# An unused buffer of 640 bytes a row ahead of x in a gated mixture-of-experts block

## The chip, the core and the metric

The kernel runs on one core of a Trainium2 chip. The metric is the device time of one execution in microseconds, median of three runs. A core has five engines that run their own instruction streams and meet at semaphores: TensorE (PE, matmuls; its weight loads are listed apart as PEld), VectorE (DVE), ScalarE (ACT), GpSimd (POOL) and SyncE (SP, which here issues DMAs). SBUF holds 128 rows (partitions); a buffer's address is the byte at which it starts in every row.

## What is computed

x has the shape 32 x 128 x 128. The first half adds a position-wise product with one of 32 matrices, chosen by an index, and the second half a shared expert and 15 routed experts, of which the three likeliest count:

```python
def _L0_xattn_ref(x, layer_idx, weight):
    w = weight[layer_idx]
    return jnp.einsum('bsd,sod->bso', x, w)

def _L0_ffn_ref(x, router_W, router_b, sW1, sb1, sW2, sb2, eW1, eb1, eW2, eb2):
    xt = x.reshape(n, d)
    shared = jax.nn.relu(xt @ sW1 + sb1) @ sW2 + sb2
    probs = jax.nn.softmax((xt @ router_W + router_b) / T, axis=-1)
    top_p, top_i = jax.lax.top_k(probs, K)
    cw = jnp.zeros((n, E)).at[jnp.arange(n)[:, None], top_i].set(top_p)
    h = jax.nn.relu(jnp.einsum('nd,edh->neh', xt, eW1) + eb1)
    ye = jnp.einsum('neh,ehd->ned', h, eW2) + eb2
    return (shared + jnp.einsum('ned,ne->nd', ye, cw)).reshape(b, l, d)

x = x + jnp.tanh(g_xattn[0]) * _L0_xattn_ref(_layernorm(x), itok_S_0_31, ctx_1024)
x = x + jnp.tanh(g_ffn[0]) * _L0_ffn_ref(_layernorm(x), ...)
```

## The kernel before

The 4096 tokens are worked through in 8 chunks of 512 (TOK), each of 16 positions times 32 batches. Every engine's program is written out by hand in the order in which it is to run; no scheduler moves anything. In each chunk TensorE runs 16 steps (u = 0 to 15, one for each expert, the shared one first). A step has six matmuls with 128 x 128 weights and a stream of 512 columns, in float32r:

- `first(c, u)`, lines 615 to 617: the first layer, three products into a bank z, `w1_hi` by `x2_hi`, `w1_hi` by `x2_lo`, `w1_lo` by `x2_hi`. Every float32 operand has been split into a high part and a rest (hi and lo).
- `second(c, u - 5)`, lines 645 to 647: the second layer of the expert five steps back, `w2_hi` by `t_hi`, `w2_lo` by `t_hi`, `w2_hi` by `t_lo`, all summed in `y_bank`.

With 8 chunks these make 762 matmuls on the six lines (the first two steps of the first chunk have lines of their own). Between them stand short matmuls for the other chunks in flight: transposes (`xn`, `xn2`, `gates_tok`, `y_sb`), the router (lines 572 and 574, in which `x2_hi` and `x2_lo` are the weights) and the position-wise product (line 533).

DVE makes t from z (line 1197, relu times gate), ACT makes `t_hi` (line 911), and POOL or DVE make `t_lo` (lines 442 and 1206). SP issues the DMAs in one queue: loads of x, a gather of 16 matrices from `ctxT` into `ctx_of_pos` for each chunk (line 291), the gates to DRAM and back, spread over all rows, into `gates_all` (line 308), and the output (line 274). At the start `gates_all` holds the raw matrices (`ctx_raw`) and part of `x_sb` the raw `w1`.

Buffers are placed in SBUF one after another, in the order in which they are declared. What the change concerns is where they start (bytes in a row, before the change):

```
w1_hi 33920    w1_lo 42112    w2_hi 50304    w2_lo 58496    w2_raw 66688    selector 78784
x_sb 78848     xn2 97280      ctx_of_pos0 101376
x2_hi0 117760  x2_hi1 119808  x2_lo0 121856  x2_lo1 123904
gates_tok 129280              gates_all 139520
t_hi0 186624 (t_hi1 to t_hi7 each 2048 on)   t_lo0 203008 (t_lo1 to t_lo7 each 2048 on)
y_sb 219392    out_sb0 221440 out_sb1 223488
```

A step's weights are 512 bytes a row, so those of expert u start 512 times u further on, and a stream of 512 columns is 2048 bytes a row. TensorE loads the weights of the next matmul while the stream of the present one runs.

Of the kernel before, what the change touches and what calls it, by code (L numbers as in the profile page):

```python
# [15 lines left out]
def gated_moe_block(nc, x, itok, ctx_w, g_xattn, g_ffn, router_W, router_b, sW1, sb1, sW2, sb2,  # L16
# [14 lines left out]
    P = 128  # L31
# [74 lines left out]
    with ctx:  # L106
        def sb(name, shape, dt=F32):
            return ctx.enter_context(nc.sbuf_tensor(name, shape, dt))
# [21 lines left out]
        b1T, neg_b1T = sb("b1T", [P, NE]), sb("neg_b1T", [P, NE])  # L130
        off_blocks = sb("off_blocks", [P, 3, BLOCK])
        selector = sb("selector", [PARTS_ROWS, NE], F32R)

        NTILE = NCHUNK * TILES
        x_sb = sb("x_sb", [P, NTILE, D])
# [1217 lines left out]
```

## Time and profile before

| | us |
|---|---|
| median of 3 runs | 248.69 |
| lowest and highest run | 248.46, 248.98 |
| the profiled execution | 246.72 |
| its span, first to last instruction | 244.9 |
| TensorE busy in the span | 234.6 |
| VectorE, GpSimd, ScalarE busy | 185.7, 161.1, 139.8 |

The profile is of one execution, and its rows add up to its own 244.9 us. A matmul's row gives its start, and a length that goes on while the next one already streams; how fast TensorE works is therefore read from start to start, and not from the lengths.

### The profile page before, as it was taken

Reading aid. Unit: us, or ns where it says so; the run is one execution under the profiler, and the core shown is the slowest. Engines: PE = TensorE matmul, PEld = TensorE weight load, DVE = VectorE, ACT = ScalarE, POOL = GpSimd, SP = SyncE. Lnnn points to the kernel's source line nnn. Section 1 sums busy time; section 2 is a strip of 40 time slices with the busy share of each in tenths; the row PEclk is TensorE's granted clock in tenths of the full one; section 3 lists DMA queues with packets and bytes.
Section 4 is the critical chain, followed back from the end, with each engine's and each line's share of the span. In section 5 each row is a group of like instructions: output and inputs, shape, how many; then the busy total and the mean of one; then the engine's idle time right before and its main releaser. Section 6 shows DMA issues by size and latency. Waiting matters only on the chain.

```text
span 244.9 us, 4806 instructions
## 1 busy us (share of the span) xinstructions
PE 234.6 (96%) x1343; PEld 187.3 (76%) x1343; DVE 185.7 (76%) x528; ACT 139.8 (57%) x268; POOL 161.1 (66%) x178
## 2 busy tenths in 40 slices
PE   7879999899999999999999999999999999999993
PEld 7737688578878878788778887888878878887881
DVE  3678798987889499977897689967897698745561
ACT  1486857466846873469427762579346645554431
POOL 3223857688985947596748866696459764897740
PEclk9999999999999999999999999999999999999999
DMA  6993497439773699459715952395017801880101
GB/s 191 287 312 109 123 375 224 129 95 351 225 245 88 172 388 313 115 192 385 242 55 181 415 186 63 97 388 212 3 48 289 349 7 49 276 367 0 46 1 43
DMA packets 30684, 46.74 MB, mean 191 GB/s; under 512 B 4393, under 2 KB 23114, under 8 KB 28610
## 3 DMA queue, kind: packets, MB, share of 16 engines
q1 hardware_dynamic: 30080, 46.17, 56.1%
q10 hardware_dynamic: 578, 0.26, 0.5%
q8 instruction: 11, 0.18, 0.3%
q14 instruction: 15, 0.12, 0.2%
HBM read 36.73 MB, written 2.34 MB: 160 GB/s over the span
## 4 chain that ended last, share of the span: by engine, by line
PE 70%; SPq 10%; DVE 7%; issue 4%; ACT 3%; DMA 2%; POOL 2%; DVEq 0%; POOLq 0%; ACTq 0%
PE z L615 9%; PE y_bank L647 9%; PE y_bank L645 9%; PE y_bank L646 9%; PE z L617 9%; PE z L616 9%; SPq L291 8%; PE y_bank L711 2%; PE att_bank L533 2%; DMA gates_all<-gates_scratch 2%; DVE t_all L1197 2%; PE att_bank L591 1%; PE flip_bank L495 1%; PE small_bank L677 1%; PE flip_bank L553 1%
## 5 line engine op out<-in xcount | busy, mean ns | idle before, releaser
L442 POOL TENSOR_TENSOR t_lo<-t_all,t_hi 128x512 fp32r<-128x512 f32 x97 | 127.0, 1320 | 49.0 <-ACT t_hi L911 48.4
L911 ACT ACTIVATE t_hi<-t_all 128x512 fp32r<-128x512 f32 x128 | 79.0, 627 | 73.4 <-DVE t_all L1197 71.9
L1197 DVE SCALAR_TENSOR_TENSOR t_all<-z,neg_b1T,gates_all 128x512 f32<-128x512 f32 x120 | 87.6, 744 | 24.5 <-PE z L617 15.0
L615 PE MATMUL z<-x_hi,w_hi 128*128 128x512 f32 x126 | 53.0, 421 | 0.2 <-ACT t_all L901 0.2
L647 PE MATMUL y_bank<-t_lo,w_hi 128*128 128x512 f32 x128 | 50.6, 395 | 0.0
L645 PE MATMUL y_bank<-t_hi,w_hi 128*128 128x512 f32 x128 | 50.5, 395 | 0.0
L646 PE MATMUL y_bank<-t_hi,w_lo 128*128 128x512 f32 x128 | 50.5, 395 | 0.0
L617 PE MATMUL z<-x_hi,w_lo 128*128 128x512 f32 x126 | 49.8, 395 | 0.0
L616 PE MATMUL z<-x_lo,w_hi 128*128 128x512 f32 x126 | 49.6, 393 | 0.0
L1206 DVE TENSOR_TENSOR t_lo<-t_all,t_hi 128x512 fp32r<-128x512 f32 x31 | 26.7, 861 | 9.1 <-ACT t_hi L911 9.1
L645 PEld LDWEIGHTS y_bank<-t_hi,w_hi 128*128 128x128 f32 x128 | 24.1, 188 | 5.8 <-ACT gates_all L886 0.4
L646 PEld LDWEIGHTS y_bank<-t_hi,w_lo 128*128 128x128 f32 x128 | 24.1, 188 | 5.7
L647 PEld LDWEIGHTS y_bank<-t_lo,w_hi 128*128 128x128 f32 x128 | 24.1, 188 | 5.6
L615 PEld LDWEIGHTS z<-x_hi,w_hi 128*128 128x128 f32 x126 | 23.8, 189 | 5.9 <-issue 1.8
L617 PEld LDWEIGHTS z<-x_hi,w_lo 128*128 128x128 f32 x126 | 23.7, 188 | 5.6
L616 PEld LDWEIGHTS z<-x_lo,w_hi 128*128 128x128 f32 x126 | 23.8, 189 | 3.9
L821 ACT ACTIVATE xn<-x_sb,shift,rstd 128x128 f32<-128x128 f32 x28 | 12.2, 484 | 6.0 <-POOL shift L423 5.8
L809 ACT ACTIVATE xn<-x_sb,shift,rstd 128x128 f32<-128x128 f32 x28 | 12.1, 483 | 1.4 <-POOL shift L403 1.4
L1110 DVE TENSOR_TENSOR x_lo<-flip_bank,x_hi 128x512 fp32r<-128x512 f32 x7 | 4.8, 691 | 5.8 <-ACT x_hi L850 5.8
L396 POOL TENSOR_TENSOR rstd<-var_eps,minus_half 128x4 f32<-128x4 f32 x8 | 8.7, 1082 | 0.7
L1024 DVE BATCH_NORM_STATS2 bn<-x_sb 128x6 f32<-128x128 f32 x32 | 6.9, 279 | 2.0 <-DMA x_sb<-in_x 2.0
L711 PE MATMUL y_bank<-ident 128*128 128x128 f32 x29 | 6.3, 397 | 1.5 <-POOL ident L376 1.5
(165 smaller groups left out, 267.0 us busy)
## 6 DMA issues: line engine op xcount, KB each, us to landing
gates_all<-gates_scratch SPq DMA_DIRECT2D x16, 1024.0 KB, 7.2
ctx_of_pos<-ctxT SPq DMA_DIRECT2D x112, 64.0 KB, 2.4
gates_all<-gates_scratch SPq DMA_DIRECT2D x14, 512.0 KB, 5.0
gates_all<-gates_scratch SPq DMA_DIRECT2D x8, 768.0 KB, 8.6
x_sb<-in_x SPq DMA_DIRECT2D x30, 64.0 KB, 2.1
out_dram<-out_sb SPq DMA_DIRECT2D x28, 64.0 KB, 1.7
gates_all<-in_ctx SPq DMA_DIRECT2D x3, 512.0 KB, 6.3
gates_all<-in_ctx SPq DMA_DIRECT2D x2, 256.0 KB, 7.8
```

Of the source, the lines that this page charges most:

```text
L291: sp.dma_start(ctx_of_pos[c % 2][:, n, :], ctxT[:, bass.ds(at[n - own[0]], 1), :].rearrange("p a o -> p (a o)"))\
L442: pool.tensor_tensor(t_lo[n][:, :], t[n], t_hi[n][:, :].bitcast(F32), ALU.subtract).then_inc(t_lo_made_pool, 1)
L615: nc.tensor.matmul(zu, w1_hi[:, u, :], x2_hi[p][:, :], start=True, stop=False)
L616: nc.tensor.matmul(zu, w1_hi[:, u, :], x2_lo[p][:, :], start=False, stop=False)
L617: nc.tensor.matmul(zu, w1_lo[:, u, :], x2_hi[p][:, :], start=False, stop=True).then_inc(z_done, 1)
L645: nc.tensor.matmul(y_bank[:, :], w2_hi[:, u, :], t_hi[n][:, :], start=c == 0 and u == 0, stop=False)
L646: nc.tensor.matmul(y_bank[:, :], w2_lo[:, u, :], t_hi[n][:, :], start=False, stop=False)
L647: mm = nc.tensor.matmul(y_bank[:, :], w2_hi[:, u, :], t_lo[n][:, :], start=False, stop=ends)
L821: last = nc.scalar.activation(xn2[:, i, :], x_sb[:, c * TILES + i, :], ACT.Identity, bias=shift2[:, i:i + 1], scale=rstd2[:, i:i + 1])
L911: nc.scalar.activation(t_hi[n][:, :], t[n], ACT.Copy).then_inc(t_hi_made, 1)
L1197: nc.vector.scalar_tensor_tensor(t[n], z[u % Z_BANKS][:, :], neg_b1T[:, u:u + 1], gates_all[:, u - 1, :], ALU.max, ALU.mult).then_inc(t_re ...
L1206: nc.vector.tensor_tensor(t_lo[n][:, :], t[n], t_hi[n][:, :].bitcast(F32), ALU.subtract).then_inc(t_lo_made_dve, 1)
```

## The change

One buffer of 160 float32 values a row (640 bytes) is declared between `selector` and `x_sb`. Nothing reads or writes it. `x_sb` and everything declared after it start 640 bytes further on; the weights, `ctxT`, `ident` and all else declared ahead stay where they were.

```diff
         off_blocks = sb("off_blocks", [P, 3, BLOCK])
         selector = sb("selector", [PARTS_ROWS, NE], F32R)
+
+
+        sb("spacer", [P, 160])
 
         NTILE = NCHUNK * TILES
         x_sb = sb("x_sb", [P, NTILE, D])
```

The instructions of all five engines, their order and their waits are the same in both kernels; only their source lines stand 3 higher. In numbers, x2_hi0 goes from 117760 to 118400, t_hi0 from 186624 to 187264, gates_all from 139520 to 140160 and x_sb from 78848 to 79488.

## Rows read from the trace of the kernel before

**Rows 1.** The page, part 1: busy us, share of the span, instructions.
```profile
span 244.9 us, 4806 instructions
PE 234.6 (96%) x1343; PEld 187.3 (76%) x1343; DVE 185.7 (76%) x528; ACT 139.8 (57%) x268; POOL 161.1 (66%) x178
```
**Rows 2.** The page, part 2: TensorE in 40 slices, in tenths, and its granted clock.
```profile
PE   7879999899999999999999999999999999999993
...
PEclk9999999999999999999999999999999999999999
```
**Rows 3.** Windows: length, busy us (and count) of each engine, clock, DMA share, GB/s.
```profile
94.00:120.00 26.00, 25.99 (x153) 20.89 (x152) 21.53 (x56) 15.46 (x31) 18.86 (x19) 1.00 0.77 249
120.00:146.00 26.00, 26.00 (x152) 20.86 (x151) 21.53 (x59) 15.68 (x31) 18.58 (x20) 1.00 0.58 204
```
**Rows 4.** The page, part 5: groups by line, count, busy us, mean ns, idle before.
```profile
L615 PE MATMUL z<-x_hi,w_hi 128*128 128x512 f32 x126 | 53.0, 421 | 0.2 <-ACT t_all L901 0.2
L647 PE MATMUL y_bank<-t_lo,w_hi 128*128 128x512 f32 x128 | 50.6, 395 | 0.0
```
**Rows 5.** TensorE's timeline, last 16 us: start, length, line; first and last rows.
```profile
223.98 0.39 PE L616 MATMUL z<-x_lo,w_hi 128*128 128x512 f32 x1
...
236.06 0.40 PE L647 MATMUL y_bank<-t_lo,w_hi 128*128 128x512 f32 x1
...
239.54 0.40 PE L647 MATMUL y_bank<-t_lo,w_hi 128*128 128x512 f32 x1
```
**Rows 6.** TensorE's timeline: the shortest pitch, and one of the longest.
```profile
92.69 0.39 PE L646 MATMUL y_bank<-t_hi,w_lo 128*128 128x512 f32 x1
92.91 0.40 PE L647 MATMUL y_bank<-t_lo,w_hi 128*128 128x512 f32 x1
...
95.67 0.40 PE L645 MATMUL y_bank<-t_hi,w_hi 128*128 128x512 f32 x1
95.92 0.40 PE L646 MATMUL y_bank<-t_hi,w_lo 128*128 128x512 f32 x1
```
**Rows 7.** TensorE's timeline where y_sb, then gates_tok, is loaded under the t_lo stream.
```profile
94.31 0.39 PE L647 MATMUL y_bank<-t_lo,w_hi 128*128 128x512 f32 x1
94.54 0.60 PE L677 MATMUL small_bank<-ident,y_sb 128*128 128x128 f32 x4
...
204.01 0.40 PE L647 MATMUL y_bank<-t_lo,w_hi 128*128 128x512 f32 x1
204.25 0.60 PE L591 MATMUL att_bank<-ident,gates_tok 128*112 128x128 f32 x4
```
**Rows 8.** TensorE's timeline where xn2, then x2_hi, is loaded under the t_lo stream.
```profile
135.99 0.40 PE L647 MATMUL y_bank<-t_lo,w_hi 128*128 128x512 f32 x1
136.22 0.60 PE L553 MATMUL flip_bank<-ident,xn 128*128 128x128 f32 x4
...
140.62 0.40 PE L647 MATMUL y_bank<-t_lo,w_hi 128*128 128x512 f32 x1
140.86 0.18 PE L572 MATMUL small_bank<-router_parts,x_hi 128*128 128x32 f32 x1
```
**Rows 9.** DMA issues of the experts' weights: count, KB each, us from issue to landing.
```profile
x_sb<-in_L_ffn_eW SPq DMA_DIRECT2D x1, 512.0 KB, 4.7
w_raw<-in_L_ffn_eW SPq DMA_DIRECT2D x1, 512.0 KB, 5.7
x_sb<-in_L_ffn_eW SPq DMA_DIRECT2D x1, 448.0 KB, 7.2
w_raw<-in_L_ffn_eW SPq DMA_DIRECT2D x1, 448.0 KB, 4.6
```
**Rows 10.** Windows of the load phase, same columns as rows 3; the last is GB/s.
```profile
14.00:15.50 1.50, 1.04 (x24) 0.50 (x24) 1.50 (x9) 1.50 (x6) 0.00 (x0) 1.00 0.98 291
15.50:17.40 1.90, 1.90 (x20) 0.74 (x12) 1.76 (x13) 1.67 (x4) 0.70 (x1) 1.00 1.16 332
```
**Rows 11.** Timelines of SP, then DVE, at 80 us: the longest wait for gates.
```profile
81.56 1.76 SPq L308 DMA_DIRECT2D gates_all<-gates_scratch  x4
...
85.93 0.75 DVE L1197 SCALAR_TENSOR_TENSOR t_all<-z,neg_b1T,gates_all 128x512 f32<-128x512 f32 x1 [3.26 <-DMA gates_all<-gates_scratch]
```
**Rows 12.** TensorE's timeline behind that wait: two pitches over the usual one.
```profile
86.99 0.40 PE L647 MATMUL y_bank<-t_lo,w_hi 128*128 128x512 f32 x1
87.38 0.26 PE L572 MATMUL small_bank<-router_parts,x_hi 128*128 128x32 f32 x1
...
89.92 0.40 PE L647 MATMUL y_bank<-t_lo,w_hi 128*128 128x512 f32 x1
90.40 0.86 PE L533 MATMUL att_bank<-ctx_of_pos,xnT 128*32 128x128 f32 x24
```

## The prediction

> **What bounds the kernel now.** I read the busy shares first. TensorE is busy for 234.6 of 244.9 us, and no other engine passes 76% [rows 1]. The slices show where the missing 10 us are: in the first ten slices and in the last one; between them TensorE stands at 9 throughout, at the full granted clock, the upper of its two levels, 2.4 GHz [rows 2]. Two stages of 26 us in the middle say it more sharply: TensorE 25.99 and 26.00 us, VectorE 21.53, GpSimd at most 18.86, DMA share 0.77 and 0.58 [rows 3]. The two groups shown of the six long ones have next to no idle time before them [rows 4]. So the end is set by how fast TensorE takes one matmul after the other, and the number that counts is the pitch, from start to start.
>
> The longest stretch without anything between gives it: from the matmul at 223.98 to that at 239.54 there are 67 pitches (the timeline lists every one), 15.56 / 67 = 0.2322 us [rows 5]. The last 15 of them, from 236.06, are of the second layer alone, with t as the stream: 3.48 / 15 = 0.232, the same as the mix of both layers. 512 columns at 2.4 GHz would take 0.2133 us, so each long matmul takes 19 ns more than its columns. There are 126 of line 615, 128 of line 647 and as many of their neighbours, 762 on the six lines: 762 x 0.2322 = 177 us of the 244.9. A nanosecond on all of them is 0.76 us. About 0.2% (0.5 us) is what a measurement of this kernel can tell from no change, so 0.65 ns on each is the point from which the change would be seen.
>
> **The change, part by part.** No instruction, wait or order changes. What changes is two things about addresses, and an address can cost only in the two places below.
>
> The first is the distance between the stream and the weights that are loaded under it. Before, x2_hi0 minus w1_hi is 83840, which is 384 beyond a multiple of 512; t_hi0 minus w2_hi is 136320, which is 128 beyond one. Since weights move by 512 from expert to expert and streams by 2048 from slot to slot, every one of the 762 pairs has one of these two remainders (384 for x, 128 for t). With 640 more they become 0 and 256. If the 19 ns came from the two reads meeting in the memory, the remainder could matter. I take the value zero for this term, on three grounds. First, all multiples of 512 are already run through, with up to 150 KB between the two, and x streams (remainder 384) and t streams (128) have the same pitch: 0.2322 in the mix, 0.232 for t alone [rows 5]. Second, the new remainders already occur in the old kernel, where the weights of a short matmul are loaded under a t_lo stream. y_sb and gates_tok are at remainder 0 from it: the pitch is 0.23 and 0.24 [rows 7]; the timeline has seven such places for y_sb, six of 0.23 and one of 0.24. xn2 and x2_hi are at remainder 256: 0.23 and 0.24 [rows 8], and over the stages six places for xn2, five of 0.23 and one of 0.24. Third, a load that never meets its stream at these remainders ought to show as a pitch nearer to 0.213 there, and a worse meeting as one over 0.25; neither is seen. The evidence has a gap, which I keep for the range: all but the places with x2_hi are transposes in plain float32, and the five undisturbed places with x2_hi (the sixth, at 86.99, stands behind a wait) read 0.24 four times and 0.23 once, so up to 0.24 against 0.232. The bounds from rows are the shortest pitch seen without a wait, 0.22, and the longest, 0.25 [rows 6]: (0.22 - 0.232) x 762 = -9.1 us and (0.25 - 0.232) x 762 = +13.7 us. These are ends of single readings with a hundredth of a microsecond of rounding in each, so they are far wider than any mean can go; the value is nearest to the rows at the new remainders, which say no change within a few nanoseconds.
>
> The second is what the DMAs write to and read from. x_sb, ctx_of_pos, gates_all and out_sb start at multiples of 256 now and 128 past one afterwards. Rows can price that, since w2_raw (66688) is already 128 past a multiple of 256 while x_sb is not, and both take the same kind of load. The 512 KB load takes 4.7 us into x_sb and 5.7 us into w2_raw; the 448 KB load 7.2 and 4.6 us [rows 9]: one comparison each way, since they queue behind one another. The rate settles it: 291 GB/s while x_sb is filled, 332 GB/s in the next stretch, where the loads into w2_raw run [rows 10]. A start at 128 is not slower, so I take zero here too. The bounds: where a DMA holds TensorE up after the load phase is one place. The spread of the gates, issued at 81.56, keeps VectorE for 3.26 us until 85.93 [rows 11], and TensorE then shows pitches of 0.39 and 0.48 us [rows 12]. If the 1.0 us in 4.7 of the worse comparison held there, 4.37 us would become 5.3, +0.9 us, all of it on TensorE, as its banks are used up; on the other side no more than the excess of the two pitches can come back, (0.39 - 0.23) + (0.48 - 0.23) = 0.4 us, of which the second is also a wait for a copy by ScalarE. The gathers (2.4 us each) have a whole chunk of 26 us ahead of their use. Elsewhere the DMA's share of 0.77 and less leaves room [rows 3], and that is the cover: gone only if the transfers took a third longer.
>
> A page bears on this term. The Trainium skill (DMA: Bandwidth & Descriptors, How a descriptor splits into AXI transactions) says that a transfer's piece that does not start at a multiple of 256 bytes needs one more transaction, with beats spent on bytes that are not used. An estimate from that page: a 4 KB piece would need 132 beats for 128, 3%, and the spread at 81.56 would land 0.13 us later, which makes the kernel 248.8 us where rows 9 and 10 say 248.7.
>
> The sum against the profiled execution is 246.7 + 0 + 0 = 246.7 us. The median of the runs is 248.69, 2.0 us (0.8%) above the one that was profiled; the terms are differences, so they go on top of the median: 248.7 us.
>
> **The rivals.**
>
> A, faster: the 19 ns over the columns are the weight read cutting into the stream, and only at the old remainders. For it: the 19 ns are there in every long matmul, both old remainders are the same by 256, and the one float32r pair at a new remainder is x2_hi. Against it: rows 7 and 8 at the new ones are not shorter. If all of it went, 762 x 0.019 = 14.5 us, so 234.2 us, with VectorE at 21.5 us of then 24 us a stage still not the bound; a fifth of it would be 2.9 us, 245.8 us, which I hold likelier than the whole. Chance 0.14 in all. The Trainium skill (TensorE: Matmul & The Clock Gate, Back-to-back issue gap) puts the gap of a 512-column matmul at 2.5 ns over its columns, 215.7 ns; an estimate from it is 762 x 16.5 ns = 12.6 us off, 236.1 us. The rows stand at 232 ns, so by that rule something costs here, and whether it is the distance is what the run tells.
>
> B, slower: a weight load at remainder 256 meets the stream more often than one at 128. It acts on the three second-layer lines, where t becomes 256 away. The price is that of the x2_hi places, 0.24 [rows 8], against 0.232: 381 x 0.008 = 3.0 us, 251.7 us; were the first layer at remainder 0 hit as much, 6.1 us, 254.8 us. It decides from 0.5 us, 1.3 ns a second-layer matmul. For it: those five readings. Against it: the same distance costs xn2 nothing, and the router's matmul also carries a semaphore wait. Chance 0.10.
>
> C, slower by DMA: the spread of the gates lands later, as bounded above, or the loads at the start do. 0.1 to 0.9 us, middle 249.2 us. Chance 0.09, mostly over 0.2%.
>
> D, the change does not do what it says: the buffer might be left out or the rest padded back. The placement of the changed kernel shows every later buffer 640 further on, so this has no chance of its own.
>
> **How the numbers follow.** No change has 0.67, A 0.14, B 0.10, C 0.09. The likeliest case gives 248.7 us, with the scatter of the runs before (0.3 us each way) and some difference between two medians 248.2 to 249.2. The range has to leave out no more than 0.2: I leave out A (0.14) and the costlier half of B (0.05) and keep C and the 3.0 us of B, so 247.9 to 251.7 us. Of the 0.67, 0.03 on each side is scatter past 0.2%. Faster: 0.14 + 0.03 = 0.17. Slower: 0.10 + 0.07 of C + 0.03 = 0.20. The same: 0.61 + 0.02 of C = 0.63.
>
> **What would show it.** In the profile of the changed kernel the stretch of 67 pitches should again last 15.5 to 15.6 us and the second layer alone 0.232. A pitch of 0.228 or less in both layers is A, and one of 0.235 or more in the t streams alone is B. For C the pitch stays and the wait of VectorE for gates at about 82 us grows beyond 3.3 us, with TensorE's pitches of 0.39 and 0.48 behind it. The prediction would be wrong in its first step if TensorE had idle time in the middle stages. It would also be wrong if the remainder acts only on a pair of float32r operands, which the old kernel has next to none of at 0 and 256.

## The result and the profile after

| | before | changed |
|---|---|---|
| median of 13 runs, us | 247.39 | 246.03 |
| lowest and highest run | 246.61, 249.52 | 245.21, 247.79 |
| the profiled execution, its span | 246.72, 244.9 | 246.38, 244.6 |

The ratio of changed to before is 0.9949, with a 95% interval of 0.9925 to 0.9973: 1.3 us faster, 0.7 to 1.9. The forecast was no change, 247.9 to 251.7 us.

The page of the changed kernel, parts 1 and 2 (busy time, then TensorE's granted clock in 40 slices), beside [rows 1] and [rows 2]:

```profile
span 244.6 us, 4806 instructions
PE 232.6 (95%) x1343; PEld 187.0 (76%) x1343; DVE 186.1 (76%) x528; ACT 139.9 (57%) x268; POOL 161.4 (66%) x178
...
PEclk9979999999999999999999999999999999999999
```

TensorE is busy for 2.0 us less. There is also a dent in the clock, in the slice from 12 to 18 us, to which I come below. The undisturbed stretch at the end answers to [rows 5]; the lines of the source are 3 higher:

```profile
223.98 0.39 PE L619 MATMUL z<-x_lo,w_hi 128*128 128x512 f32 x1
...
235.81 0.39 PE L650 MATMUL y_bank<-t_lo,w_hi 128*128 128x512 f32 x1
...
239.21 0.39 PE L650 MATMUL y_bank<-t_lo,w_hi 128*128 128x512 f32 x1
```

The same 67 pitches take 15.23 us: 0.2273 us for 0.2322. The last 15, the second layer alone, take 3.40 us, 0.2267 for 0.232. So the distance counts, in both layers. There are 693 steps from one long matmul to the next that nothing holds up in either trace; together they are 2.5 us shorter, 3.6 ns each. It is less than 5 because the shorter pitch only settles some ten matmuls after each interruption: in the changed kernel the second to the sixth pitch behind one are 231.7 ns in the mean, and from the tenth on 226.9; before, they are 232.6 and 232.5.

The kernel as a whole got half of that. The transposes at line 553 (now 556) mark the chunks; there are seven of them. Of before, then of the changed kernel, the fourth mark (in the course of the fourth chunk) and the seventh:

```profile
109.59 0.60 PE L553 MATMUL flip_bank<-ident,xn 128*128 128x128 f32 x4
...
189.41 0.60 PE L553 MATMUL flip_bank<-ident,xn 128*128 128x128 f32 x4
```
```profile
110.11 0.60 PE L556 MATMUL flip_bank<-ident,xn 128*128 128x128 f32 x4
...
189.94 0.60 PE L556 MATMUL flip_bank<-ident,xn 128*128 128x128 f32 x4
```

The three stages between them last 79.82 us before and 79.83 after, although their long matmuls take some 1.0 us less. From the last mark to the last long matmul it is 50.13 us before and 49.27 after: 0.86 us gained, in the last two chunks, in which no xn has to be made and transposed any more. A window of 26 us shows the difference too; the columns are as in [rows 3], where TensorE stood at 25.99:

```profile
94.00:120.00 26.00, 25.78 (x152) 20.89 (x151) 21.56 (x60) 15.80 (x31) 18.56 (x21) 1.00 0.73 245
```

The time went into waits. One is at the transposes of xn (line 495, now 498). TensorE's timeline of before, then of the changed kernel:

```profile
141.56 0.26 PE L574 MATMUL small_bank<-router_parts,x_lo 128*128 128x16 f32 x1
141.67 0.66 PE L495 MATMUL flip_bank<-ident,xn 128*128 128x128 f32 x4
```
```profile
141.98 0.26 PE L577 MATMUL small_bank<-router_parts,x_lo 128*128 128x16 f32 x1
142.40 0.63 PE L498 MATMUL flip_bank<-ident,xn 128*128 128x128 f32 x4 [0.16 <-ACT xn L812]
```

0.11 us has become 0.42, and the releaser is ScalarE's normalisation (norm1). In the stages on either side 0.14 has become 0.41 and 0.39; the step to the transposes of the gates (line 591, now 594) grows besides by 0.06 to 0.08 us a stage. Together that is 1.0 us in the three stages, as much as the pitches gave. Part 4 of the page, the chain that ended last, moved with it; of before, then of the changed kernel:

```profile
PE 70%; SPq 10%; DVE 7%; issue 4%; ACT 3%; DMA 2%; POOL 2%; DVEq 0%; POOLq 0%; ACTq 0%
```
```profile
PE 60%; DVE 15%; issue 8%; ACT 7%; POOL 5%; DMA 2%; ACTq 0%; DVEq 0%; POOLq 0%
```

From 110 to 190 us the chain of before is TensorE's alone. In the changed kernel it leaves TensorE in each of the three stages: up to the transposes of line 498 at 142.40 us it runs for some 30 us mostly through GpSimd (rstd and t_lo) and ScalarE (x_hi and norm1), and up to line 594 at 153.27 and 179.88 us for 7 us through VectorE's way to gates_tok. Of the chain, the pieces just ahead of the first two:

```profile
141.77 0.49 ACT xn L812
...
151.58 1.40 DVE gates_tok L1170 x2
```

The start differs for another reason. The window from 12 to 18 us, of before and then of the changed kernel:

```profile
12.00:18.00 6.00, 4.38 (x47) 2.35 (x46) 4.66 (x24) 5.12 (x13) 1.23 (x2) 1.00 1.12 313
```
```profile
12.00:18.00 6.00, 4.38 (x42) 2.04 (x40) 4.65 (x24) 4.54 (x12) 1.34 (x2) 0.78 1.19 285
```

In this execution part of that window was granted at the lower level, 1.2 GHz. The first product of line 533 (536) in a chunk's course starts at 29.6 us against 28.3. This 1.3 us is the execution's and not the change's: the same dent stands in the traces of e7 and e14, which have no spacer (0.80 and 0.86 over that window), and not in those of e2, e6 and e10, which have one (1.00). What sets it off stays open. TensorE's wait for the matrices at 8 us, 1.19 us here and 0.66 before, doesn't: it is 1.17 us in e10, without a dent, and 0.47 us in e14, with one. Nor does its wait of 1.5 us up to some 14.3 us, the last before the dent, which stands in every trace of the block. Of 43 executions of before beside the experiments (one of 586 us left out) 13 have a mean granted clock of 0.993 or less and take 248.3 us in the mean, the others 247.0 us; of the 13 of the changed kernel six take 247.0 us and seven 245.7 us, so the change is worth 1.3 us in either group. The two profiled spans, one of each group, add up so: +1.3 at the start, -0.8 from there to the first of the two marks, 0.0 in three stages, -0.86 behind, -0.3 in all (244.9 to 244.6). The same remainders modulo 512 with a clean start are in e2: 243.8 us, 1.1 less than before.

Of the transfers, those under way while the chunks run did not get slower. The DMA issues, with the median to landing last, which in the trace of before was 7.2 us for the first line here and 5.0 us for the second; the third and fourth answer to [rows 9], 4.7 and 7.2 us:

```profile
gates_all<-gates_scratch SPq DMA_DIRECT2D x16, 1024.0 KB, 7.1
gates_all<-gates_scratch SPq DMA_DIRECT2D x14, 512.0 KB, 4.6
x_sb<-in_L_ffn_eW SPq DMA_DIRECT2D x1, 512.0 KB, 5.6
x_sb<-in_L_ffn_eW SPq DMA_DIRECT2D x1, 448.0 KB, 7.5
```

The loads at the start did change. The traces of the experiments below show that this one is the address, of x_sb or of what moves with it: the 512 KB load into x_sb takes 4.7 to 5.0 us in the five with x_sb at a multiple of 256 bytes (before, e3, e7, e9, e14) and 5.5 to 6.1 us in the eight with x_sb 128 bytes past one (the changed kernel, e2, e4, e6, e10 to e13). These loads are written in pieces of 512 bytes. The end doesn't feel it: at full clock the first product of line 533 starts at 28.3 and 28.7 us in before and e3, and at 28.5, 28.1 and 28.2 us in e2, e6 and e10.

### The profile page after: what moved, and what is told of

Read it like the earlier page. It is cut to its first block, busy times and chain, and to the rows that moved or that the text cites. A ratio compares the mean times of both kernels' runs of the same rounds, so it can differ in the third digit from the quotient of the medians.

```text
span 244.6 us, 4806 instructions
## 1 busy us (share of the span) xinstructions
PE 232.6 (95%) x1343; PEld 187.0 (76%) x1343; DVE 186.1 (76%) x528; ACT 139.9 (57%) x268; POOL 161.4 (66%) x178
## 4 chain that ended last, share of the span: by engine, by line
PE 60%; DVE 15%; issue 8%; ACT 7%; POOL 5%; DMA 2%; ACTq 0%; DVEq 0%; POOLq 0%
PE z L618 8%; PE y_bank L648 8%; PE y_bank L650 8%; PE z L620 8%; PE y_bank L649 8%; PE z L619 8%; DVE t_all L1200 3%; POOL t_lo L445 2%; PE att_bank L536 2%; DVE gates_tok L1170 2%; ACT xn L812 2%; ACT t_hi L914 2%; PE flip_bank L498 2%; DMA x_sb<-in_x 2%; ACT xn L824 1%
## 5 line engine op out<-in xcount | busy, mean ns | idle before, releaser
L650 PE MATMUL y_bank<-t_lo,w_hi 128*128 128x512 f32 x128 | 50.0, 391 | 0.0
L649 PE MATMUL y_bank<-t_hi,w_lo 128*128 128x512 f32 x128 | 49.9, 390 | 0.0
L620 PE MATMUL z<-x_hi,w_lo 128*128 128x512 f32 x126 | 49.3, 391 | 0.0
L399 POOL TENSOR_TENSOR rstd<-var_eps,minus_half 128x4 f32<-128x4 f32 x8 | 8.7, 1082 | 0.7
L422 POOL TENSOR_TENSOR rstd<-var_eps,minus_half 128x4 f32<-128x4 f32 x7 | 7.3, 1040 | 0.6
```

The lines of the kernel that those rows point to most:

```text
L620: nc.tensor.matmul(zu, w1_lo[:, u, :], x2_hi[p][:, :], start=False, stop=True).then_inc(z_done, 1)
L649: nc.tensor.matmul(y_bank[:, :], w2_lo[:, u, :], t_hi[n][:, :], start=False, stop=False)
L650: mm = nc.tensor.matmul(y_bank[:, :], w2_hi[:, u, :], t_lo[n][:, :], start=False, stop=ends)
```

## The experiments

Two theories for the pitch: the distance between the stream and the weights, or the place at which the stream itself starts. A third, that other engines or DMAs write elsewhere, goes with them.

**e1: the pitch by itself.** A kernel of its own: one float32r buffer, nothing on TensorE but groups of 60 matmuls, one group for each pair of places (w and s stand for the weights' and the stream's, in bytes; the cut below sums up the groups, which are written out one by one). There are 22 groups, of which eight are shown.

```diff
+for k in range(60):
+    nc.tensor.matmul(bank[k % 2], big[:, w // 4:w // 4 + 128], big[:, s // 4:s // 4 + 512], start=True, stop=True)
```

> The block is left out; TensorE alone runs 22 groups of 60 matmuls of 128x512 in float32r, each group with one place for the stream and one for the weights in one buffer, so the output is not the block's. Distance theory (the two reads meet in the memory, and how often depends on their distance modulo 512 bytes or a divisor of it): groups with the distances of the kernel before (remainder 384 and 128) have a pitch of about 232 ns, groups with those of the changed kernel (0 and 256) about 227 ns, also where the weights are moved under a fixed stream or both are moved together; 512-byte steps beyond change nothing. Start theory (what counts is where the stream itself starts, modulo 256): the pitch follows the stream's start and not the weights'. Third theory (other engines or DMAs that write at other places): all 22 groups have one pitch, within 1 ns.

TensorE's timeline; one row is one group, start, length, line and count. A group's length less the 0.39 us of its last matmul, over 59, is its pitch:

```profile
39.21 14.11 PE L45 MATMUL bank<-big 128*128 128x512 f32 x60
53.16 13.81 PE L47 MATMUL bank<-big 128*128 128x512 f32 x60
66.81 14.15 PE L49 MATMUL bank<-big 128*128 128x512 f32 x60
80.80 13.78 PE L51 MATMUL bank<-big 128*128 128x512 f32 x60
...
191.79 13.77 PE L67 MATMUL bank<-big 128*128 128x512 f32 x60
205.40 14.11 PE L69 MATMUL bank<-big 128*128 128x512 f32 x60
...
233.29 14.11 PE L73 MATMUL bank<-big 128*128 128x512 f32 x60
...
288.49 13.76 PE L81 MATMUL bank<-big 128*128 128x512 f32 x60
```

| line | stream, weights (bytes) | distance modulo 512 | pitch, ns |
|---|---|---|---|
| 45 | 65536, 128 | 384 (x before) | 232.5 |
| 47 | 65664, 128 | 0 (x changed) | 227.5 |
| 49 | 65792, 128 | 128 (t before) | 233.2 |
| 51 | 65920, 128 | 256 (t changed) | 226.9 |
| 67 | 65536, 256 | 0, the weights moved | 226.8 |
| 69 | 65536, 384 | 128, the weights moved | 232.5 |
| 73 | 65664, 256 | 384, both moved | 232.5 |
| 81 | 69760, 128 | 0, 4096 further | 226.6 |

Line 45 and line 67 have the same stream and differ by 5.7 ns: it is not where the stream starts, and no other engine or DMA is at work while the groups run. Lines 47 and 51 are alike, and lines 45 and 49 nearly so: the distance theory holds here, modulo 256.

**e2, e3: another size.** The spacer of 160 values becomes 32 (e2) or 64 (e3).

```diff
-        sb("spacer", [P, 160])
+        sb("spacer", [P, 32])
```

> The unused buffer has 128 bytes a row instead of 640, so the remainders modulo 512 of all distances are those of the changed kernel (0 and 256), and the rest is 512 bytes nearer. Distance theory modulo 512 or a divisor, and start theory: long stretches of TensorE go to 226.7 ns a matmul as in the changed kernel, mean of the undisturbed pitches 228 to 229.5. If the distance counts modulo 1024 or more: another pitch than 226.7, or that of the kernel before (232.5).

> The unused buffer has 256 bytes a row: the x streams go from remainder 384 to 128, the t streams from 128 to 384, so the two remainders of the kernel before are swapped. Distance theory modulo 256: mean pitch as before, 232 to 233 ns. Distance theory modulo 512 with unlike effects of 128 and 384: something else. Start theory modulo 256: as before, 232.5.

The first and the last of 67 pitches at the end, of e2, then of e3:

```profile
223.16 0.39 PE L619 MATMUL z<-x_lo,w_hi 128*128 128x512 f32 x1
...
238.38 0.39 PE L650 MATMUL y_bank<-t_lo,w_hi 128*128 128x512 f32 x1
```
```profile
224.17 0.39 PE L619 MATMUL z<-x_lo,w_hi 128*128 128x512 f32 x1
...
239.75 0.40 PE L650 MATMUL y_bank<-t_lo,w_hi 128*128 128x512 f32 x1
```

15.22 us, 227.2 ns, with 128 bytes; 15.58 us, 232.5 ns, with 256. In the block as by itself, 256 is the period. One execution each took 245.55 and 246.93 us, beside one of before of 247.27; single executions differ by more than the change, and it is the pitch that tells here.

**e4: weights and streams moved together.**

```diff
         ctxT = sb("ctxT", [P, NMAT, P])
+        sb("spacer", [P, 160])
         w1_hi, w1_lo = sb("w1_hi", [P, NE, H], F32R), sb("w1_lo", [P, NE, H], F32R)
```

> The 640 bytes stand ahead of the weights (behind ctxT), so that weights and streams move together: all streams start where they start in the changed kernel, and all distances to the w1 and w2 weights are those of the kernel before. Distance theory: 232.5 ns as before, no gain. Start theory: 226.7 ns in long stretches, as in the changed kernel. Theory of DMAs and other engines (their buffers are all moved as in the changed kernel): as in the changed kernel.

```profile
225.64 0.39 PE L617 MATMUL z<-x_lo,w_hi 128*128 128x512 f32 x1
...
240.51 0.39 PE L648 MATMUL y_bank<-t_lo,w_hi 128*128 128x512 f32 x1
```

64 pitches in 14.87 us, 232.3 ns: as before, though each stream, x_sb and gates_all start where they do in the changed kernel. Its one execution took 248.38 us, at a mean granted clock of 0.990.

**e9: the weights alone.** Moved by 128 bytes, and all later buffers by 512.

```diff
         ctxT = sb("ctxT", [P, NMAT, P])
+        sb("spacer_w", [P, 32])
...
-        sb("spacer", [P, 160])
+        sb("spacer", [P, 96])
```

> The weights are moved by 128 bytes and all that follows by 512 in all, so that streams, x_sb, gates_all and all other later buffers start where they did modulo 512 and only the weights stand otherwise: distances 0 and 256 modulo 512, or 0 modulo 256. Distance theory modulo 256: long stretches at 226.7 ns, mean of undisturbed pitches about 228.7, as in the changed kernel. Start theory, and any theory of other engines or DMAs: 232.5 as before.

```profile
224.44 0.39 PE L620 MATMUL z<-x_lo,w_hi 128*128 128x512 f32 x1
...
239.65 0.39 PE L651 MATMUL y_bank<-t_lo,w_hi 128*128 128x512 f32 x1
```

15.21 us for 67, 227.0 ns: all that follows stands where it did modulo 512, and the gain comes with the weights at another remainder. (Its one execution, 246.81 us, had a granted clock of 0.991.) With e4 this shows that in the block, too, it is the distance.

**e5: the distance in steps of 16 bytes.** The kernel of e1 with groups of 48.

> The block is left out; TensorE alone runs 24 groups of 48 matmuls of 128x512, weights at one place, the stream moved in steps of 16 bytes through one period of 256, then at 4 and 8 bytes and at steps past 256. Theory 'only a distance that is a multiple of 256 is good': 226.7 ns at remainder 0, 232 to 235 ns at every other. Theory 'the meeting depends smoothly on the distance': pitches between, perhaps one under 226.7 somewhere (e1 showed 228.9 at remainder 320 modulo 512). If the period is 512 and not 256, the places at 272 to 448 differ from those at 16 to 192.

```profile
39.23 11.05 PE L45 MATMUL bank<-big 128*128 128x512 f32 x48
...
206.46 11.05 PE L75 MATMUL bank<-big 128*128 128x512 f32 x48
...
228.55 11.52 PE L79 MATMUL bank<-big 128*128 128x512 f32 x48
...
262.07 11.15 PE L85 MATMUL bank<-big 128*128 128x512 f32 x48
```

Length less 0.39, over 47: 226.8 ns at remainder 0 (line 45) and at 240 (line 75), 236.8 at 4 bytes (line 79), 229 at 64 and 320 (line 85, 228.9). The others lie between 230 and 235, but for 227.5 at 512, which is remainder 0 again. So neither theory is quite right: pitches between the two do occur, there are two good places and not one, and none of the 24 is under 226.8. One pair of places, 65728 and 128, gave 229 ns here and 233 in e1 behind another group. There the pitch also depends on what went before; that stays open.

**e8: its own weights or the next ones.** Two weight tiles and two streams alternate. The next weights are therefore also those of the matmul before, and the two can't be told apart here.

```diff
-big[:, w // 4:w // 4 + 128], big[:, s // 4:s // 4 + 512]
+big[:, w[k % 2] // 4:w[k % 2] // 4 + 128], big[:, s[k % 2] // 4:s[k % 2] // 4 + 512]
```

> The block is left out; TensorE alone runs groups of 60 matmuls of 128x512 in which two weight tiles and two streams alternate, the tiles 128 apart modulo 256. First and fifth group: each stream is at remainder 0 modulo 256 from its own weights and 128 from those loaded under it. Second and sixth: 128 from its own, 0 from the next ones. Third: 0 from both; fourth: 128 from both. Theory 'the stream meets the load of the next weights': groups 2, 3 and 6 at 226.7 ns, groups 1, 4 and 5 at 232 to 234. Rival 'the distance to its own weights counts': groups 1, 3 and 5 at 226.7, groups 2, 4 and 6 at 232 to 234.

```profile
39.88 13.87 PE L45 MATMUL bank<-big 128*128 128x512 f32 x60
53.59 13.96 PE L47 MATMUL bank<-big 128*128 128x512 f32 x60
67.39 13.78 PE L49 MATMUL bank<-big 128*128 128x512 f32 x60
81.01 14.16 PE L51 MATMUL bank<-big 128*128 128x512 f32 x60
```

Remainder 0 to its own weights alone (line 45): 228.5 ns. To the next ones alone (47): 230.0. To both (49): 226.9. To neither (51): 233.4. Both theories fail as either-or: each of the two distances takes off some of the 6.5 ns. That the reads meet in the memory is therefore a picture only; what is shown is that the distance to a stream's own weights counts, and the distance to the other tile too.

**e6, e7: where the gain of the stages went.** norm1 is moved from step 0 of a chunk to step 13 of the one before, with the spacer (e6) and without (e7).

```diff
-    LATE_4 = dict(stats1=4, means1=5, rsqrt1=5)
-    LATE = dict(stats1=3, means1=4, rsqrt1=4)
-    A_USUAL = dict(norm1=0, transpose1=3, copy1=3, cross=4, add=5, stats2=7, rsqrt2=9, norm2=10)
+    LATE_4 = dict(stats1=4, means1=5, rsqrt1=5, norm1=13)
+    LATE = dict(stats1=3, means1=4, rsqrt1=4, norm1=13)
+    A_USUAL = dict(transpose1=3, copy1=3, cross=4, add=5, stats2=7, rsqrt2=9, norm2=10)
```

> The changed kernel, with the normalisation of x for the chunk after next (norm1) moved from step 0 of a chunk to step 13 of the chunk before. Theory 'the shorter pitch is given back in a wait of the transposes of xn for ScalarE, whose burst at steps 0 to 3 sets them': the gaps of 390 to 417 ns ahead of line 498 in the stages from 120 to 198 us go, each stage gets some 0.3 us shorter (about 1.3 us in all), 244.5 to 245 us against 246.0. Rival 'a loop elsewhere, the gates of DVE, sets the stage': the wait for gates_tok grows by what the other loses, and the time stays at 246.

> The same move in the kernel before, without the spacer. Theory 'ScalarE's burst binds only once the pitch is short': no gain over 0.3 us against before, since line 495 waits next to nothing there; pitch 232.5 as before. Rival 'the move is good by itself': the same gain in microseconds as in the changed kernel.

The timeline of e6: the fourth and the seventh mark, with the place of the wait between them:

```profile
108.48 0.60 PE L556 MATMUL flip_bank<-ident,xn 128*128 128x128 f32 x4
...
140.11 0.26 PE L577 MATMUL small_bank<-router_parts,x_lo 128*128 128x16 f32 x1
140.22 0.66 PE L498 MATMUL flip_bank<-ident,xn 128*128 128x128 f32 x4
...
187.57 0.60 PE L556 MATMUL flip_bank<-ident,xn 128*128 128x128 f32 x4
```

The 0.42 us is 0.11 again, and three stages last 79.09 us, 0.74 less than in the changed kernel. e6 takes 245.35 us, median of 8, against 247.19 for before: ratio 0.9917 (0.9888 to 0.9946), a little short of what was expected. e7 takes 247.40: ratio 1.0023 (0.9996 to 1.0049), and its three stages last 79.81 us (from 110.67 to 190.48). The move is worth something only together with the short pitch. e6 is the best version found; its interval overlaps that of the changed kernel, and it is the stages that tell them apart.

**e10, e11, e12: the rest of it.** All three start from e6.

(Of each edit only the part of the line that changes.)

```diff
e10
-gates=7, transpose3=9, copy3=8
+gates=7, transpose3=10, copy3=9
e11
-else [1, 5, 9, 13]
+else [1, 9, 11, 13]
e12
-    LATE = dict(stats1=3, means1=4, rsqrt1=4, norm1=13)
+    LATE = dict(stats1=9, means1=10, rsqrt1=11, norm1=13)
```

> The changed kernel with norm1 moved (as e6) and, besides, the transposes of the gates one step later (step 10 for 9, their copy 9 for 8). If the wait of 450 to 480 ns ahead of line 594 for VectorE is the rest of what is given back, it falls to 230 and each stage of 26.35 us loses up to 0.25 us: 244.3 against 245.4. If the spread of the gates through DRAM then comes too late for the next chunk, VectorE waits for it and the stages get longer than 26.35 us.

> The changed kernel with norm1 moved (as e6) and VectorE's share of the t_lo steps taken out of its burst: steps 1, 9, 11, 13 for 1, 5, 9, 13. If VectorE's burst from step 3 to 7 sets the gates, they are ready 0.7 us sooner, the wait ahead of line 594 goes, and each stage loses up to 0.25 us (244.3 us). If GpSimd can't take step 5 in time, line 650 waits for t_lo, and the time grows.

> The changed kernel with norm1 moved (as e6) and the statistics of the chunk three ahead taken out of VectorE's burst before the gates (stats1 and means1 from steps 3 and 4 to 9 and 10, rsqrt1 from 4 to 11). If VectorE's queue from step 3 to 7 sets the gates, they come up to 1.2 us sooner, the wait of 450 to 480 ns ahead of line 594 falls to 230, and the stages go from 26.35 to about 26.1 us: 244.3 us. If the floor of a stage is elsewhere, the wait shows up at another line and the stages stay at 26.35 us or more.

None beat e6: 245.89 us (0.9961, 0.9933 to 0.9990), 247.20 (0.9975, 0.9940 to 1.0010) and 250.64 us (1.0109, 1.0052 to 1.0167). None of the three gains that were looked for came. In e10 the wait ahead of line 594 is gone, but 0.47 to 0.49 us now stand ahead of the router (line 575), which waits for the hi and lo parts of x; the three stages go from 26.36 to 26.57 us. In e11 the step to line 594 grows to 0.74 us in most stages, so taking VectorE's share of t_lo out of its burst did not bring the gates sooner. (Five of its ten executions have a mean granted clock of 0.991 or less, which is part of the 247.20; the other five, 245.87 to 246.68 us, are still above e6.) In e12 stages last 28.1 us, and the step to line 594 is 0.45 us as in e6.

**e13, e14: one long matmul of six left out.** The product of w2_lo and t_hi is missing, of the changed kernel (e13) and of the kernel before (e14).

```diff
-                nc.tensor.matmul(y_bank[:, :], w2_lo[:, u, :], t_hi[n][:, :], start=False, stop=False)
```

> The changed kernel without the product of w2_lo and t_hi (line 649), so one long matmul of six is left out and the output lacks that part. TensorE has 3.6 us less work in a stage. If a loop through VectorE, ScalarE and GpSimd holds the stages at about 26.6 us, they stay above 26 us; if TensorE is still what counts, they fall to about 23 us.

> The same left out of the kernel before. If the other engines' loop is the floor, its stages are as long as those of e13 within 0.1 us, although the pitch differs by some 4 ns; if TensorE counts, they are 0.3 us longer.

Windows from mark to mark, the fourth to the seventh, all three of e13, then the last one of e14; the columns are as in [rows 3], the granted clock third from the end:

```profile
111.74:139.58 27.84, 24.95 (x138) 19.23 (x137) 21.89 (x62) 15.77 (x32) 19.06 (x21) 0.94 0.65 217
139.58:165.81 26.23, 23.46 (x138) 18.16 (x137) 21.82 (x62) 15.89 (x32) 19.11 (x21) 1.00 0.59 203
165.81:193.70 27.89, 25.00 (x139) 19.15 (x137) 20.86 (x54) 15.77 (x32) 17.43 (x17) 0.94 0.43 153
```
```profile
167.34:193.65 26.31, 23.71 (x139) 18.20 (x138) 20.84 (x54) 15.89 (x32) 17.48 (x17) 1.00 0.45 162
```

With 128 long matmuls fewer, some 29 us of TensorE's work, one execution each took 246.17 and 246.12 us. The three stages last 81.96 and 82.06 us, and not 69 or 70. In each kernel two of them hold a stretch of 3.4 us at the lower clock and last 27.8 to 27.9 us. The third, at full clock throughout, is clean: 26.23 us in e13 and 26.31 in e14, against 26.6 with all matmuls. So 3.6 us less of TensorE's work took 0.3 to 0.4 us off a stage, with either pitch. The costliest waits of TensorE in e13 are, in the list of waits, with total, times and longest:

```profile
PE att_bank L594 <- DVE gates_tok L1172: 5.9, 5, 1.2
PE small_bank L575 <- ACT x_hi L852: 3.9, 4, 1.0
```

The stages with the dents say that TensorE is not out of it altogether: 3.4 us at half the clock made them 1.6 us longer, although TensorE waits in them too.

## Why the prediction was wrong

**The sign and the range.** No change was forecast and A, "the 19 ns over the columns are the weight read cutting into the stream, and only at the old remainders", was given 0.14 and left outside the range. The result is A in direction and by its place in the trace, in part: 5 ns of the 19. Of the 2.7 us between the 248.7 that was likeliest and 246.03, the change is only half: the three executions of before that the forecast stood on, 248.46 to 248.98 us, were among the longer ones, and 13 of them have their median at 247.39.

**The step that failed** is the term of the distance, "I take the value zero for this term". It measured -3.6 ns over 693 undisturbed steps, -2.5 us in all, and -5 ns in a long stretch. Of its three grounds:

- "All multiples of 512 are already run through" is right and is no ground. The period is 256 (e1, e3), and both old remainders, 384 and 128, are the same one modulo 256. The text of A said so, and the sum did not weigh it.
- "The new remainders already occur" [rows 7, 8] is right as to the weights loaded under the stream. But at those places t_lo was 128 from its own weights. That is the second group of e8, 230.0 ns, and in a hundredth of a microsecond it reads 0.23, as does 0.232. A single pitch can't show 5 ns, and a pitch that has been disturbed settles only over about ten more.
- "A load that never meets its stream at these remainders ought to show as a pitch nearer to 0.213 there" assumed the size of the effect. The best pitch of 24 places in e5 is 226.8 ns. The remaining 13 ns over the columns weren't taken away at any of these 24 places.

**B** fell: remainder 256 is as good as 0 (e1, lines 47 and 51). Its five readings of 0.24 at x2_hi were of the old pitch: in the changed kernel x2_hi is as far from t_lo as before, and the same places read 0.22 and 0.23 (141.06 to 141.28 us, and the five others).

**C** fell as to the time, and not as to the transfers. The gates' spreads landed no later by more than 0.1 us in the medians, and the wait for the gates at 86 us was no longer there. But "a start at 128 is not slower" was misread from [rows 9, 10], which compare loads that queue behind one another and windows that hold other transfers as well: the 512 KB load into x_sb takes some 0.8 us longer at such a start (4.7 to 5.0 against 5.5 to 6.1 us), and zero was right for the sum only because nothing waits for it long enough. The Trainium skill (DMA: Bandwidth & Descriptors, How a descriptor splits into AXI transactions) has the extra cost for bytes that are fetched below the start, and here the side written to moved; the direction agrees with the loads in pieces of 512 bytes. The 3% that the prediction worked out for pieces of 4 KB do not show in the spreads (7.0 to 7.3 us to landing for the 1024 KB ones at either start).

The estimate from the Trainium skill (TensorE: Matmul & The Clock Gate, Back-to-back issue gap), 215.7 ns, was reached nowhere; the best here is 226.8 ns in e5. The same section of the Trainium skill has that formula for an isolated matmul, and for a stream of weight loads and matmuls with 512 columns about 131 ns. No pitch here is near that; the measurement decides.

**What bounds the kernel** was the other step that missed. "The end is set by how fast TensorE takes one matmul after the other" is true of the kernel before, whose chain in the middle stages is TensorE's alone, and it stayed true of the last two chunks, where 0.86 us came through. What it left out is how close the next limit lies. In the three stages between the marks 1.0 us of shorter pitches gave nothing, and e13 and e14 took 3.6 us a stage from TensorE and got 0.3 to 0.4 us. A share of 25.99 in 26 us hid this. A matmul's row is 0.39 us long at a pitch of 0.23, so a wait of up to 0.16 us doesn't show as idle time; the steps to the gates' transposes of 0.40 us were of that kind. The right words would have been: a stage is 26.6 us long by TensorE, and a loop through TensorE, ScalarE, VectorE and GpSimd is within 0.4 us of that. Of that loop one link is shown by an experiment, ScalarE's burst with norm1 (e6 against e7); VectorE's way to the gates is seen in the chain and in the wait ahead of line 594, GpSimd's part in the chain alone, and the three experiments on the rest (e10 to e12) got nothing out of it. What holds the stages at 26.36 us in e6 stays open.

## What to carry to other kernels

Where TensorE streams float32r back to back, look at the start-to-start pitch over a stretch of tens of matmuls, and place the streams at a multiple of 256 bytes from the weights, here with a spacer of 128 bytes (e2); it was worth 2% of the pitch, 232.3 to 227.2 ns, and 0.5% of the kernel. What else moves with the spacer may pay for it: loads into a buffer 128 bytes past a multiple of 256 took 0.8 us longer here, at a place where it cost nothing. Before expecting the gain in the end time, take work from the engine that seems to be the bound and see whether the stage follows. If it doesn't, the gain turns into waits, and the first of them may go by moving another engine's work out of its burst.

## What the runs showed of the hardware

- The pitch of a 128x512 float32r matmul with its own weight load depends on the distance between stream and weights modulo 256 bytes: 226.8 ns at 0 and at 240, 229 to 237 ns elsewhere, worst at 4 bytes (e5).
- Both distances count, to the weights in use and to those of the neighbouring matmul: 228.5 ns with the first at 0, 230.0 ns with the second, 226.9 ns with both and 233.4 ns with neither (e8).
- After an interruption the pitch at the good remainders takes about ten matmuls to settle, which is why 5 ns in long stretches are 3.6 ns in the mean.
- A 512 KB load in pieces of 512 bytes into a buffer 128 bytes past a multiple of 256 took 5.5 to 6.1 us to landing (eight traces), at a multiple of 256 4.7 to 5.0 us (five).
- A granted clock at the lower level for part of the first 20 us went with a start of the chunks about 1.3 us later, with and without the spacer; executions with a mean granted clock of 0.993 or less took 1.3 us more in either kernel.
